# Second norm of a two-layer graph network: the bias as one bf16 product of its three exact parts, and the inverse counts taken three blocks ahead instead of two

### What does this kernel compute?

```python
h = jnp.maximum(_layernorm(x), 0.0)
summed = jax.ops.segment_sum(gated, src, num_segments=N)          # layer 0, N = 50000 rows of 64
counts = jax.ops.segment_sum(jnp.ones(...), src, num_segments=N)
x = x + summed / jnp.maximum(counts, 1.0)[:, None]
h = jnp.maximum(_layernorm(x), 0.0)                               # the second norm
...
agg = jnp.einsum('nrf,rb->nbf', agg_rel, coeff).reshape(N, B * F) # layer 1
x = x + relu(agg @ W.reshape(B * F, O) + h_bias + h @ loop_weight)
```

### Which lines change?

The bias is loaded once into 96 partitions, split by VectorE into three bf16 parts that sum to it exactly, and each third of the partitions keeps one part. TensorE then forms ones-by-bias as a bf16 product over 96 partitions, whose left side has a one in one partition of each third; the right side of 64 columns is read eight times by a broadcast. The load of the bias row into eight copies, before the stage, is gone. In the second norm the counts of block c+3, instead of c+2, are inverted in VectorE's step for block c, and so GpSimd's product for that block may start a step earlier; the third `invert` now stands ahead of the loop.

```diff
+        bias3 = sb("bias3", [3 * RELS, D])
+        bias3r = sb("bias3r", [3 * RELS, D])
+        bias3b = [sb(f"bias3b{k}", [3 * RELS, D], BF16) for k in range(3)]
+        bias_part = sb("bias_part", [3 * RELS, D], BF16)
+        one_each = sb("one_of_each_third", [3 * RELS, P], BF16)
...
+            sp.dma_start(bias3[:, :], hbias.partition_broadcast(3 * RELS)).then_inc(loaded_w, 16)
...
-            sp.dma_start(bias_row.rearrange("o (t f) -> o t f", f=D),
-                         hbias.partition_broadcast(BT).rearrange("(o t) f -> o t f", o=1)).then_inc(bias_loaded, 16)
...
-                mm(p_out[:, :], ones32[0:1, :], bias_row, start=True, stop=False,
-                   skip_group_check=True)
+                mm(p_out[:, :].rearrange("p (t f) -> p t f", f=D), one_each[:, :],
+                   bias_part[:, :].rearrange("k (o f) -> k o f", o=1).broadcast_to([3 * RELS, BT, D]),
+                   start=True, stop=False, skip_group_check=True)
...
-            pe.wait_ge(bias_loaded, 16)
+            pe.wait_ge(bias_ready, 1)
...
             prepare_weights()
+            def prepare_bias():
+                done(v.tensor_copy(bias3b[0][:, :], bias3[:, :]))
+                done(v.tensor_tensor(bias3r[:, :], bias3[:, :], bias3b[0][:, :], ALU.subtract))
+                done(v.tensor_copy(bias3b[1][:, :], bias3r[:, :]))
+                done(v.tensor_tensor(bias3[:, :], bias3r[:, :], bias3b[1][:, :], ALU.subtract))
+                done(v.tensor_copy(bias3b[2][:, :], bias3[:, :]))
+                for k in range(3):
+                    done(v.tensor_copy(bias_part[k * RELS:(k + 1) * RELS, :], bias3b[k][k * RELS:(k + 1) * RELS, :]))
+                v.tensor_scalar(one_each[:, :], relp[0:3 * RELS, 0:1].broadcast_to([3 * RELS, P]), 0.0, None,
+                                ALU.is_equal).then_inc(bias_ready, 1)
+            prepare_bias()
...
-                    if within(c + 2):
-                        invert(c + 2, (b + 2) % 4, uses + (b + 2) // 4)
+                    if within(c + 3):
+                        invert(c + 3, (b + 3) % 4, uses + (b + 3) // 4)
...
             invert(1, 1, 0)
             add_pooled(0, 0, 0)
+            invert(2, 2, 0)
             norms()
```

More of the change, by code:

```diff
@@ L159, in gnn_kernel @@
         msum, mrest = msg1
-        bias_row = rowsT[0:1, :]
         g_flat = [G[b][:, :, :].rearrange("p q e -> p (q e)") for b in range(2)]
@@ L276, in gnn_kernel @@
         edge_normed = sem("edge_normed")
-        bias_loaded = sem("bias_loaded")
+        bias_ready = sem("bias_ready")
         ends_ready = sem("tile_ends_ready")
@@ L437, in _ @@
             sp.dma_start(bgs[D:D + 1, :], bg.rearrange("(o f) -> o f", o=1)).then_inc(loaded_w, 16)
-            assert n + 3 == 12
+            sp.dma_start(bias3[:, :], hbias.partition_broadcast(3 * RELS)).then_inc(loaded_w, 16)
+            assert n + 4 == 13
             sp.wait_ge(padded, 2)
@@ L725, in _ @@
             tr = nc.tensor.transpose
-            pe.wait_ge(loaded_w, 12 * 16)
+            pe.wait_ge(loaded_w, 13 * 16)
             pe.wait_ge(made, 2)
@@ L993, in prepare_weights @@
             def prepare_weights():
-                dve.wait_ge(loaded_w, 12 * 16)
+                dve.wait_ge(loaded_w, 13 * 16)
                 dve.wait_ge(w2_folded, 1)
```

### What did one profiled run look like?

One profiled execution on the slowest core, in us unless ns is written; L12 is line 12 of the kernel. 1 busy time (PEld: TensorE's weight loads), 2 busy tenths in 40 slices (PEclk: granted clock), 3 DMA queues, 4 the chain that ended last, 5 costly groups with the idle time before them and its releaser, 6 DMA issues.

```text
span 2801.2 us, 72991 instructions
## 1 busy us (share of the span) xinstructions
PE 2075.8 (74%) x22421; PEld 1633.6 (58%) x22422; DVE 1776.9 (63%) x4178; ACT 1014.7 (36%) x1975; POOL 1383.9 (49%) x1341
## 2 busy tenths in 40 slices
PE   4566665347777777777688989999898888888880
PEld 1334443236666666656555567777777777777770
DVE  6989876247667776776678745555555555555545
ACT  1228875335555555555344422222212211111110
POOL 5678788766666667676122244433333333332300
PEclk9777776578889898898866679998889989888975
DMA  5222222271111111111155521111111111111119
GB/s 219 35 32 40 37 32 37 26 204 27 24 24 24 23 23 24 23 24 23 34 169 168 160 59 37 34 36 32 30 28 28 28 29 27 28 28 24 28 35 336
DMA packets 150472, 159.56 MB, mean 57 GB/s; under 512 B 41370, under 2 KB 117290, under 8 KB 150410
## 3 DMA queue, kind: packets, MB, share of 16 engines
q1 hardware_dynamic: 82632, 90.92, 10.4%
q0 software_dynamic: 52608, 42.08, 9.9%
q10 hardware_dynamic: 15170, 25.85, 2.4%
HBM read 103.83 MB, written 54.91 MB: 57 GB/s over the span
## 4 chain that ended last, share of the span: by engine, by line
PE 43%; DVE 17%; issue 16%; POOL 9%; DVEq 8%; DMA 5%; ACT 1%; SPq 0%; POOLq 0%; ACTq 0%
PE p_out L902 13%; PE p_sum L925 12%; PE p_sum L837 8%; POOL rows L527 4%; PE coefficients L893 4%; POOL message_sums L538 4%; DMA message_sums<-tile_sums,sum_rows 2%; DVEq L1314 2%; DVE edge_stats L1158 2%; DVE weighted L1324 2%; PE p_out L871 2%; PE p_out L875 1%; DVE edge_stats L1143 1%; DVEq L1393 1%; DVE node_table L1314 1%
## 5 line engine op out<-in xcount | busy, mean ns | idle before, releaser
L571 POOL DMA_INDIRECT rows<-h_rows,gather_rows x392 | 369.8, 943 | 690.7 <-PE p_tr L886 586.8
L527 POOL DMA_INDIRECT rows<-in_x,sorted_gather_rows x576 | 555.4, 964 | 248.6 <-issue 168.2
L837 PE MATMUL p_sum<-msg_hi,weighted 128*128 128x65 bf16 x2704 | 399.5, 215 | 176.6 <-DVE node_table L1314 115.8
L925 PE MATMUL p_sum<-msg_hi,same 128*128 128x64 bf16 x2344 | 362.7, 212 | 122.8 <-issue 83.3
L837 PEld LDWEIGHTS p_sum<-msg_hi,weighted 128*128 x2704 | 282.9, 105 | 213.2 <-issue 206.5
L902 PEld LDWEIGHTS p_out<-wpair,weighted 128*128 128x128 f32 x3136 | 390.5, 203 | 18.4 <-issue 5.5
L837 PE MATMUL p_sum<-msg_mid,weighted 128*128 128x64 bf16 x2704 | 400.0, 212 | 0.0
L837 PE MATMUL p_sum<-msg_lo,weighted 128*128 128x64 bf16 x2704 | 399.0, 208 | 0.0
L902 PE MATMUL p_out<-wpair,weighted 128*128 128x64 f32 x3136 | 384.9, 284 | 0.6 <-ACT msg_lo L710 0.6
L1387 DVE TENSOR_TENSOR weighted<-coefficients,hT 128x2048 f32<-128x2048 f32 x98 | 224.5, 2291 | 250.3 <-PE coefficients L893 250.3
L925 PE MATMUL p_sum<-msg_mid,same 128*128 128x64 bf16 x2344 | 361.1, 207 | 0.0
(11 more groups left out here) (204 smaller groups left out, 3816.4 us busy)
## 6 DMA issues: line engine op xcount, KB each, us to landing
segment_types<-in_edge_type SPq DMA_DIRECT2D x97, 192.0 KB, 2.9
message_sums<-weighted ACTq DMA_DIRECT2D x13, 980.0 KB, 15.8
node_table<-message_sums SPq DMA_DIRECT2D x6, 2080.0 KB
x_rows<-weighted SPq DMA_DIRECT2D x48, 256.0 KB
h_rows<-hb SPq DMA_DIRECT2D x48, 256.0 KB
weighted<-x_rows SPq DMA_DIRECT2D x48, 256.0 KB
out<-weighted ACTq DMA_DIRECT2D x48, 256.0 KB
rows<-in_x,sorted_gather_rows POOLq DMA_INDIRECT x576
```

Source lines behind the costliest of these rows:

```text
L527: pool.indirect_dma_start(out=rows[b][:, u, e, :], out_offset=None, in_=x[:, :], in_offset=bass.IndirectOffsetOnAxis(ap=place, axis=0)).th ...
L571: pool.indirect_dma_start(out=rows1[b][:, u, :], out_offset=None, in_=h1_dram[:, :], in_offset=bass.IndirectOffsetOnAxis(ap=gidx[:, 0, t:t ...
L837: m = mm(step_sum[:, ds(half, 1), r, 0:w].rearrange("p k w -> p (k w)"), hot[:, ds(half, 1), at:at + P].rearrange("p k n -> p (k n)"), par ...
L925: m = mm(step1[:, ds(half, 1), r, :].rearrange("p k w -> p (k w)"), hot1[:, ds(half, 1), at:at + P].rearrange("p k n -> p (k n)"), part[b] ...
```

### How fast was the old version?

| | |
|---|---|
| time, median of 3 runs | 2809.17 us (2804.07 to 2812.74) |
| the profiled execution's own time | 2802.99 us |
| its span | 2801.2 us |
| busy: TensorE (PE) / VectorE (DVE) / ScalarE (ACT) / GpSimd (POOL) | 74% / 63% / 36% / 49% |
| mean granted clock of TensorE, as a share of full speed | 0.828 |

### What did the forecast say?

Two loops of nearly equal length, VectorE with GpSimd and TensorE, were taken to hold the second norm. Gains of 11 and some 4 us, less about 2 for preparation, made 13 us less: 2796 us, 80% range 2768 to 2808.

### Faster or slower?

The edit saved 0.66% of the run time.

The changed kernel takes 2789.25 us (median of 4 runs, 2786.33 to 2791.63) against 2806.99 us before (4 runs): 17.7 us less, a ratio of 0.9934 with a 95% interval of 0.9913 to 0.9954. The profiled execution has a span of 2789.8 us at a mean granted clock of 0.826; before it was 2801.2 us at 0.828.

The account below looks back on a forecast made before the run.

Parts of the forecast that it names:

- TensorE's loop of 4.85 us falls to about 3.7 us and no longer binds: Second norm: the bias as one bf16 pass hides under ScalarE's copy, cutting TensorE's loop from 4.85 to about 3.7 us.
- the guessed quarter: Second norm, TensorE: a block's bias product was guessed to shrink to a quarter of its 2.00 us.
- about 4 was forecast: Second norm: blocks that TensorE bound were to give some 4 us more.
- The add gains 0.23 of the 1.13 us it waits, since it then takes turns with GpSimd's product: Second norm, VectorE's add: ready at hb's end but held by GpSimd's running product, it wins 0.23 us of 1.13.
- 11 us was forecast: Second norm: the add's gain of 0.23 us a block, taken over 49 blocks.
- The rest of the wait is not lost to a signal but to the turn-taking: Second norm: without turn-taking between add and product, up to 1.13 us a block would come off, 55 us at most.
- The preparation of the bias costs about 2 us: At the start: nine added short VectorE steps, about 2 us by estimate.
- The product collides with more steps and makes the kernel slower: Second norm: GpSimd's freed product hits more VectorE steps, costing 0.3 us a block, 15 us, giving 2824 us; slower 0.05.

### Why was the prediction right?

The main cause: in the second norm a round of one block fell from 4.63 to 4.22 us, because both loops that held it, of nearly the same length, were shortened: VectorE with GpSimd by the earlier counts, and TensorE by the bf16 bias. From the first write of the normed rows hb to the last, that is 222.2 us before (224.7 in a second profile) and 202.4 after, 20 to 22 us. The earlier counts by themselves took 12 to 14 us off, the bf16 bias by itself 6 to 8. The measured gain of 17.7 us in all (2806.99 to 2789.25) is this, less some 1.4 us at the start, within the scatter of the layer that follows (1167.0 and 1172.8 us in the two profiles before, 1174.3 after).

Point by point:

- **TensorE's loop of 4.85 us falls to about 3.7 us and no longer binds.** Right. The bias of a block went from two f32 records of 1.056 us to one bf16 record of 0.634 us, a third and not the guessed quarter, and it lies beside ScalarE's copy. The profile before had a row to take this size from: TensorE's product of coefficients, 96 partitions by 512 columns in bf16 as well, took 0.379 us at the median and 0.635 at the longest. A round of TensorE's work without the wait for hb is 3.87 us in a block of the changed kernel at 1500 us (4.31 us from one block's transposes to the next, 0.44 of it waiting). With the bias alone changed, the rounds fell from 222.2 and 224.7 us to 216.4: 6 to 8 us, where about 4 was forecast without a working. What went were the longest rounds: before, 19 of 48 took 4.86 us or more (21 in the second profile), with the bias alone none took over 4.79.
- **The add gains 0.23 of the 1.13 us it waits, since it then takes turns with GpSimd's product.** Right in kind, short in size; this is the term that was mis-sized. On top of the bias, the earlier counts shortened the rounds from 216.4 to 202.4 us, 14.0 us or 0.29 us a round, where 11 us was forecast. The sum took off the gap of 0.23 us between the product's end and the add's start in one block, and left the add its 0.69 us behind the product. In fact an add that starts while the product runs ends 0.55 us behind it, 0.14 us sooner; why, no run shows. The one block was not the mean either: with the bias alone the adds ended 0.72 to 0.93 us behind the product, 0.80 on average, and with both 0.54 to 0.55, so that 0.25 of the 0.29 us lie here.
- **The rest of the wait is not lost to a signal but to the turn-taking.** Shown by moving GpSimd's product: with the counts inverted right behind the add, so that the product runs beside the two row reductions, the product fell from 1.39 to 1.04 us and the add from about 1.5 to 0.69 us, the reductions stayed at 0.69 and 0.68, a round took 3.65 us and the kernel 2759.75 us. With the product over half of the columns the add took 1.11 us. So up to 0.84 us a round that the change could have had stayed hidden in an add that looks busy. The Trainium skill states the same in its page "SBUF — State Buffer", section "Who interferes with whom": a VectorE instruction with two inputs in SBUF contends with a GpSimd instruction that reads SBUF, the ports that the two engines share are an exclusive lock, the order of issue decides which of the two blocks, and a reduction never contends on trn2. The trace agrees, with 1.53 against 0.69 us for the add behind the product, 1.42 against 1.04 us for the product behind the write of hb, and 0.69 and 0.68 us for the reductions beside it.
- **The preparation of the bias costs about 2 us.** Right in size: hb of the first block starts at 1400.7 us instead of 1399.3, and at 1400.9 and 1401.2 with the bias alone. With the counts alone, which have no such preparation, it starts at 1399.3. Over all profiles it is 1400.1 to 1402.7 us with the preparation and 1398.9 to 1399.3 without.
- **The product collides with more steps and makes the kernel slower.** It did not: the centring and the reductions kept their 0.67 to 0.68 us.

In the rounds the two parts nearly add up. Against the first profile of the kernel before, the bias alone took off 5.8 us and the counts alone 11.9, together 17.7, and both took off 19.8; against the second it is 8.3 and 14.4, together 22.7, and 22.3 with both. So each loop bound a part of the blocks, and each part of the change helps by itself. With the counts alone TensorE, at 4.93 us a round at the lower clock level, held VectorE back through ScalarE's queue in some of the blocks.

In the whole the parts do not add: the medians fell by 14.4, 12.3 and 17.7 us. The bias alone gained more than its rounds, since the layer behind it was about 10 us shorter in two profiles each. The granted clock in the first 20 us of that layer was 0.86 and 0.87 with the bias alone, and 0.50 in the kernel before, with the counts alone and with both. Why it was, is open. The forecast says nothing of this layer; that the whole gain came out so near to that of the rounds rests on its length being about the same before and with both, which was luck.

### What carries over to other kernels?

When a wait between two engines is taken away by working further ahead, ask what the released work will then run beside: here the wait for the product became a part of the add's own duration. With the bias alone the adds waited 48.7 us in all for GpSimd; working a block further ahead took all but 0.9 us of this waiting away, and won 14.0 us. Put GpSimd's two-tensor work beside VectorE instructions that read one tensor (here the row reductions); the same number of operations, moved by a few lines, took 29.5 us more off, with a higher granted clock in the stage as a part of it. An instruction whose duration has doubled, with no idle time before it, is a wait that the busy share does not show.

### What did the runs show of the hardware?

The order of start decides which of VectorE and GpSimd stands still: behind hb the product took 1.42 us instead of 1.04, and with the product first hb took 1.56 us instead of 0.69, before the change as well as in the second profile of it (longest hb 1.568 us).

A higher granted clock of TensorE does not go with more busy time here: in the same 40 us it was 0.59 with TensorE busy for 30.70 us (the change) and 0.83 with 26.63 us (the product moved, rounds of 3.65 us). The busy time is itself longer at the lower level, and these 30.70 us held fewer matmul records (120 against 137), so the numbers do not say which of the two sets the other. In the second profile of the kernel before, it stood at the lower level of 1.2 GHz throughout, with TensorE busy nearly all the time:

```profile
1480.00:1520.00 40.00, 39.42 (x113) 24.09 (x112) 31.74 (x67) 15.67 (x32) 10.44 (x9) 0.50 0.53 165
```

Layer 1, which no edit touched, took between 1156.1 and 1174.3 us over the eight profiles; a comparison of two executions alone could not have told a stage's gain of 6 us from that. The clock level of TensorE in its first 20 us, 0.50 in five profiles and 0.86 or 0.87 in three, parts the long from the short.
